# A transformer layer on eight cores: the residual rows are added in the linear stage, and the first twelve weighted sums come two row tiles after their scores

### Which function is being tuned?

```python
x = encoding
encR = x @ R                                        # [4096, 1024]
A = softmax(encR @ x.T + causal_mask)               # row by row
y1 = layernorm(x + A @ x)
h = gelu(bitlinear(y1, W1, b1))                     # W1 4096 x 1024
out = layernorm(y1 + bitlinear(h, W2, b2))          # W2 1024 x 4096

def bitlinear(x, W, b):
    w_scale = clip(mean(abs(W)), EPS)               # one scale for the whole matrix
    Wq = clip(round(W / w_scale), -1, 1) * w_scale
    x_scale = clip(max(abs(x), axis=-1), EPS)       # one scale per row
    xq = clip(round(x * 127 / x_scale), -128, 127) * x_scale / 127
    return xq @ Wq.T + b
```

### What was edited?

The residual row tiles are no longer read in the attention stage. ScalarE (instead of VectorE) scales pav by the reciprocal row sum into one of two buffers, which is stored; in the linear stage each row tile is read back together with its row tile of enc, and VectorE adds them (ysum) there; the row sums, squares and variance of the first layernorm follow there too, tile by tile (square_first on ScalarE, variance, rstd_first on GpSimd).

The weight chunks get six buffers in the first phase and four later instead of five and three. The last six chunks summed of W1 stay in their buffers until they are made ternary, as do the last four of W2, so that 118 chunk reads remain of 128. The sums begin at row tile 4 instead of 2, and the middle phase at 15 instead of 14. ScalarE no longer writes absolute values back over the chunk, and takes its sums after the row tile's pav.

The weighted sums of tiles 0 to 10 follow the scores of the tile after next; from tile 11 on they follow the next tile's as before. The transposes of the encoding are issued at other row tiles.

```diff
-NY = 8
+NY = 6
...
-W_STEPS = [("sum", n) for n in range(32)]
-for _n in range(32):
-    W_STEPS += [("quant", _n), ("sum", 32 + _n)]
-W_STEPS += [("quant", 32 + _n) for _n in range(32)]
-W_PHASES = [(2, 12, 0, 32), (14, 20, 32, 96), (22, 26, 96, 128)]
-W_SLOT = [n % 5 if n < 32 else n % 3 for n in range(NL)]
...
+    loads, steps = [], []
+    count = {"sum": 0, "quant": 0}
+    def load(chunk, slot):
+        loads.append(Chunk(chunk, slot))
+        return loads[-1]
+    def step(kind, c):
+        c.readers.append((kind, count[kind], len(steps)))
+        steps.append((kind, count[kind], c))
+        count[kind] += 1
+    rows = []
+    for n in range(32):
+        rows.append(load(n, n % 6))
+        step("sum", rows[-1])
+    stay = {c.slot: c for c in rows[26:]}
+    todo = list(range(26))
+    for slot in (4, 5):
+        step("quant", stay[slot])
+    sums = list(range(32, 64))
+    k = 0
+    for slot in range(4):
+        step("quant", stay[slot])
+        step("sum", load(sums.pop(0), slot))
+    while todo:
+        step("quant", load(todo.pop(0), k % 4))
+        k += 1
+        if len(sums) > 4:
+            step("sum", load(sums.pop(0), k % 4))
+            k += 1
+    rows = []
+    while sums:
+        rows.append(load(sums.pop(0), k % 4))
+        step("sum", rows[-1])
+        k += 1
+    for c in rows:
+        step("quant", c)
+    for n in range(32, 60):
+        step("quant", load(n, k % 4))
+        k += 1
+    return loads, steps
+W_LOADS, W_STEPS = weight_plan()
+W_QCHUNK = [c.chunk for kind, _, c in W_STEPS if kind == "quant"]
+W_PREV = []
+_last = {}
+for _c in W_LOADS:
+    W_PREV.append(_last.get(_c.slot, [None])[-1])
+    _last.setdefault(_c.slot, []).append(_c)
+    _c.nth = len(_last[_c.slot])
+W_MIXED = 32 + 64
+W_PHASES = [(4, 13, 0, 32), (15, 20, 32, W_MIXED), (22, 26, W_MIXED, 128)]
+SCALE_AT = (15, 22)
...
-T_UPTO = [6, 8, 9, 10, 11, 12, 14, 16, 18, 20, 21] + [min(22 + o, NT) for o in range(22)]
...
+T_UPTO = [4, 4, 6, 8, 9, 10, 12, 12, 15, 18, 20, 20, 21, 22, 24, 24, 25, 26, 28, 28, 29, 30] + [NT] * 11
...
+LAG2 = 12
+AV_AT = [[o - 2] if 2 <= o < LAG2 else [o - 2, o - 1] if o == LAG2 else [o - 1] if o > LAG2 else []
+         for o in range(NT + 1)]
...
-        def eres(sl):
+        def ost(sl):
...
         def wslot(sl):
-            if sl < 3:
-                return med[:, 31744 + 2048 * sl:31744 + 2048 * (sl + 1)].bitcast(F32)
-            return big[:, 28672 + 2048 * (sl - 3):28672 + 2048 * (sl - 2)].bitcast(F32)
+            if sl < 4:
+                return med[:, 29696 + 2048 * sl:29696 + 2048 * (sl + 1)].bitcast(F32)
+            return big[:, 28672 + 2048 * (sl - 4):28672 + 2048 * (sl - 3)].bitcast(F32)
...
         def y1t(sl):
-            if sl < 3:
+            if sl < 2:
                 return wslot(sl)
-            if sl < 6:
-                return eres(sl - 3)
-            return med[:, 19456 + 2048 * (sl - 6):19456 + 2048 * (sl - 5)].bitcast(F32)
+            if sl < 5:
+                return med[:, 19456 + 2048 * (sl - 2):19456 + 2048 * (sl - 1)].bitcast(F32)
+            return ost(0)
+        def xin(sl):
+            return wslot(2 + sl) if sl < 2 else ost(1)
...
-                if o >= 1:
-                    qi, j = ORDER[o - 1], (o - 1) % 3
-                    q.wait_ge(s_avfree, o)
-                    q.dma_start(y1pre_h[128 * qi:128 * (qi + 1), :], eres(j)).then_inc(s_y1st[j], 16)
-                if o == NT - 1:
-                    xq_transp(0)
+                for a in AV_AT[o]:
+                    qi, j = ORDER[a], a % 2
+                    q.wait_ge(s_avfree, a + 1)
+                    q.dma_start(y1pre_h[128 * qi:128 * (qi + 1), :], ost(j)).then_inc(s_ost[j], 16)
...
-            def eres_load(o):
-                q.dma_start(eres(o % 3), enc[128 * ORDER[o]:128 * (ORDER[o] + 1), :]).then_inc(
-                    s_eres[o % 3], 16)
...
             def w_loads(o):
-                while seen["ld"] < NL:
+                while seen["ld"] < len(W_LOADS):
                     n = seen["ld"]
-                    p = wr.prev[n]
+                    c, p = W_LOADS[n], W_PREV[n]
                     if p is not None:
-                        if p >= w_due(o):
+                        kind, j, at_step = p.readers[-1]
+                        if at_step >= w_due(o):
                             break
-                        kind, c = W_STEPS[p]
                         if kind == "sum":
-                            q.wait_ge(s_wabs, w_index("sum", c) + 1)
+                            q.wait_ge(s_wabs, j + 1)
                         else:
-                            w_stores(w_index("quant", c) + 1)
-                    if n in (3, 4):
+                            w_stores(j + 1)
+                    if n in (4, 5):
                         q.wait_ge(s_rcv, 8)
                         q.wait_ge(s_rca, 8)
-                    q.dma_start(wslot(W_SLOT[n]), w_src(W_STEPS[n][1])).then_inc(s_wld[W_SLOT[n]], 16)
+                    q.dma_start(wslot(c.slot), w_src(c.chunk)).then_inc(s_wld[c.slot], 16)
                     seen["ld"] += 1
             def y1_load(k):
-                q.wait_ge(s_y1st[k % 3], 16 * (k // 3 + 1))
-                q.dma_start(y1t(k % NY), y1pre_h[128 * ORDER[k]:128 * (ORDER[k] + 1), :]).then_inc(
-                    s_y1ld[k % NY], 16)
+                q.wait_ge(s_ost[k % 2], 16 * (k // 2 + 1))
+                rows_of = slice(128 * ORDER[k], 128 * (ORDER[k] + 1))
+                q.dma_start(y1t(k % NY), y1pre_h[rows_of, :]).then_inc(s_y1ld[k % NY], 16)
+                q.dma_start(xin(k % 3), enc[rows_of, :]).then_inc(s_xin[k % 3], 16)
+            def rstd_first(k):
+                q.wait_ge(s_epiA, k + 1)
+                q.tensor_tensor(rstdA[:, k % 4:k % 4 + 1], uA[:, k % 2:k % 2 + 1], nhalf,
+                                ALU.pow).then_inc(s_rstdA, 1)
             q.wait_ge(s_rld[4], 16)
             enc_loads(8)
-            for o in range(3):
-                eres_load(o)
             for o in range(NT + 1):
-                enc_loads(T_UPTO[o] + 5)
                 if o >= 1:
                     w_loads(o)
+                enc_loads(T_UPTO[o] + 5 if o < 11 else T_UPTO[o] + 3)
                 if o == LASTG - 1:
                     w_stores(64)
-                if 2 <= o < NT - 1:
-                    q.wait_ge(s_sqA, o - 1)
-                    q.wait_ge(s_y1st[(o + 1) % 3], 16 * ((o - 2) // 3 + 1))
-                    eres_load(o + 1)
                 if o == LASTG:
                     q.wait_ge(s_ps, ps.index["E", NG - 1, 7] + 1)
                     q.dma_start(b1st, b1r_i[:, :]).then_inc(s_brow, 16)
                     q.dma_start(b2st, b2r_i[:, :]).then_inc(s_brow, 16)
-                    q.wait_ge(s_wq, 64)
-                if o == LASTG + 1:
-                    for k in range(3):
+                    for k in range(2):
                         y1_load(k)
+                if o == NT - 1:
                     q.wait_ge(s_nhalf, 1)
-                    q.wait_ge(s_epiA, LASTG)
-                    q.tensor_tensor(rstdA[:, 0:LASTG], uA[:, 0:LASTG], nhalf, ALU.pow).then_inc(s_rstdA, 1)
+                    rstd_first(0)
             q.wait_ge(*av_done[NT - 1])
             for j in range(3):
@@ -544,37 +602,54 @@
                 q.dma_start(w2pairs(c).rearrange("p (r c) -> p r c", r=4),
                             w2q_h[512 * c:512 * (c + 1), :].rearrange(
                                 "(r p) c -> p r c", r=4, p=128)).then_inc(s_w2[c], 16)
-            q.wait_ge(s_epiA, NT)
-            q.tensor_tensor(rstdA[:, LASTG:NT], uA[:, LASTG:NT], nhalf[:, 0:NT - LASTG],
-                            ALU.pow).then_inc(s_rstdA, 1)
-            for j in range(3):
-                q.wait_ge(s_y1st[j], 16 * ((NT - 1 - j) // 3 + 1))
+            for j in range(2):
+                q.wait_ge(s_ost[j], 16 * (NT // 2))
+            q.wait_ge(*av_done[NT - 1])
+            for k in range(2, 4):
+                if k == 3:
+                    q.wait_ge(s_ysum, 1)
+                y1_load(k)
+            rstd_first(1)
             for i in range(NT + 2):
-                if i + 3 < NT:
-                    k = i + 3
+                if i >= 2:
+                    n = i - 2
+                    q.wait_ge(s_epiB, n + 1)
+                    q.tensor_tensor(rstdB[:, n % 2:n % 2 + 1], uB[:, n % 2:n % 2 + 1], nhalf,
+                                    ALU.pow).then_inc(s_rstdB, 1)
+                if i + 2 < NT:
+                    rstd_first(i + 2)
+                if i >= 2:
...
             def w_sums(lo, hi):
-                for n in range(lo, hi):
-                    kind, c = W_STEPS[n]
+                for kind, j, c in W_STEPS[lo:hi]:
                     if kind == "sum":
-                        sl = W_SLOT[n]
-                        q.wait_ge(s_wld[sl], 16 * (wr.nth[n] + 1))
-                        q.activation(wslot(sl), wslot(sl), AF.Abs,
```

(184 more changed lines are left out.)

28 lines of the change are left out of this document (10 added, 18 removed).

### What did one profiled run look like?

One profiled execution on the slowest core, in us unless ns is written; L12 is line 12 of the kernel. 1 busy time (PEld: TensorE's weight loads), 2 busy tenths in 40 slices (PEclk: granted clock), 3 DMA queues, 4 the chain that ended last, 5 costly groups with the idle time before them and its releaser, 6 DMA issues.

```text
span 1742.5 us, 22698 instructions; the slowest of 8 cores (1712.6 to 1742.5 us)
## 1 busy us (share of the span) xinstructions
PE 1533.2 (88%) x7172; PEld 676.7 (39%) x7172; DVE 879.1 (50%) x2013; ACT 422.8 (24%) x810; POOL 219.0 (13%) x368
## 2 busy tenths in 40 slices
PE   5466698775759999987999999999999999999995
PEld 1123243332324444433444444444444444444442
DVE  2233235434446686244646565656556565656552
ACT  2242333222222132122222222121212121213120
POOL 2111101222221231012000000000000000000000
PEclk8688799887979999998999999999999999999998
DMA  9999999888878698367334343424252524253321
GB/s 239 196 216 206 183 208 203 209 206 204 200 187 213 153 257 166 88 206 206 72 73 97 72 100 69 110 60 112 57 112 58 111 63 106 63 106 67 78 56 49
DMA packets 328838, 236.73 MB, mean 136 GB/s; under 512 B 285520, under 2 KB 285520, under 8 KB 328720
## 3 DMA queue, kind: packets, MB, share of 16 engines
q1 hardware_dynamic: 285104, 89.77, 30.1%
q0 software_dynamic: 41312, 139.22, 29.1%
q10 hardware_dynamic: 2304, 6.29, 1.1%
HBM read 132.97 MB, written 41.94 MB: 100 GB/s over the span
## 4 chain that ended last, share of the span: by engine, by line
PE 69%; DMA 13%; SPq 5%; DVE 4%; issue 4%; ACT 2%; POOL 1%; DVEq 0%; ACTq 0%; POOLq 0%
PE pav L1029 25%; PE bank L1014 25%; PE pav L971 7%; PE bank L950 6%; DMA med<-w1t 5%; PE bank L936 3%; SPq L406 3%; DMA med<-med 3%; DMA med<-w2t 3%; SPq L429 2%; ACT med L602 1%; DMA ones_sb<-ones_i 1%; DMA big<-big 1%; PE bank L1006 1%; DVE med L652 1%
## 5 line engine op out<-in xcount | busy, mean ns | idle before, releaser
L1014 PE MATMUL bank<-big,med 128*128 128x512 fp8e4 x2048 | 455.4, 381 | 0.0
L1029 PE MATMUL pav<-big,med 128*128 128x512 fp8e4 x2048 | 447.2, 379 | 1.7 <-DVE med L818 1.7
L629 ACT ACTIVATE big<-bank,stats 128x512 f32<-128x512 f32 x256 | 176.0, 688 | 690.3 <-PE bank L1014 690.0
L971 PE MATMUL pav<-big,med 128*128 128x512 bf16 x1056 | 254.8, 403 | 94.1 <-DMA med<-med 54.5
L1029 PEld LDWEIGHTS pav<-big,med 128*128 128x128 bf16 x2048 | 200.4, 98 | 243.3 <-issue 1.9
L1014 PEld LDWEIGHTS bank<-big,med 128*128 128x128 bf16 x2048 | 195.6, 98 | 249.0 <-issue 23.7
L950 PE MATMUL bank<-big,med 128*128 128x512 bf16 (+3 forms) x1152 | 240.2, 366 | 29.9 <-DVE med L683 28.4
L772 DVE TENSOR_REDUCE stats<-big 128x1 f32<-128x512 f32 x256 | 169.7, 682 | 100.6 <-ACT big L629 99.8
L971 PEld LDWEIGHTS pav<-big,med 128*128 128x128 bf16 x1056 | 107.3, 103 | 232.8 <-issue 124.7
L950 PEld LDWEIGHTS bank<-big,med 128*128 128x128 bf16 x1152 | 111.4, 100 | 152.4 <-issue 36.5
L818 DVE SCALAR_TENSOR_TENSOR med<-pav,stats,med 128x1024 f32<-128x1024 f32 x32 | 41.1, 1284 | 233.4 <-PE pav L1032 233.4
(11 more groups left out here) (90 smaller groups left out, 876.3 us busy)
## 6 DMA issues: line engine op xcount, KB each, us to landing
med<-w2t POOLq DMA_DIRECT2D x64, 512.0 KB, 5.8
med<-w1t POOLq DMA_DIRECT2D x52, 512.0 KB, 8.8
med<-enc POOLq DMA_DIRECT2D x32, 512.0 KB, 7.9
y1pre_h<-med SPq DMA_DIRECT2D x32, 512.0 KB, 6.2
med<-y1pre_h POOLq DMA_DIRECT2D x32, 512.0 KB, 4.8
out<-med POOLq DMA_DIRECT2D x32, 512.0 KB, 3.0
big<-enc POOLq DMA_DIRECT2D x32, 256.0 KB, 13.1
big<-w1t POOLq DMA_DIRECT2D x12, 512.0 KB, 13.4
```

The source lines that it names most:

```text
L629: q.activation(hbig[:, 512 * sup:512 * (sup + 1)], bank[pf.slot[i, sup]][:, :], AF.Gelu, scale=s1c[:, i % 2:i % 2 + 1]).then_inc(s_g, 1)
L971: mm = t.matmul(pav[:, 512 * hf:512 * (hf + 1)], AT_sb(sl)[:, 128 * (bb % 4):128 * (bb % 4 + 1)], etm(bb)[:, 512 * hf:512 * (hf + 1)], sta ...
L1014: mm = t.matmul(bank[pf.slot[i, sup]][:, :], xf[:, 128 * d:128 * (d + 1)], w1tb(d)[:, 512 * sup:512 * (sup + 1)], start=False, stop=(d == 7))
L1029: t.matmul(pav[:, 512 * hf:512 * (hf + 1)], hf_[:, 128 * c:128 * (c + 1)], w2tb(c)[:, 512 * hf:512 * (hf + 1)], start=(c == 0), stop=False)
```

### How long did it take before?

| | |
|---|---|
| time, median of 3 runs | 1746.49 us (1744.21 to 1748.86) |
| the profiled execution: its own time | 1744.26 us |
| its span (slowest core; all cores 1712.6 to 1742.5) | 1742.5 us |
| TensorE (PE) busy | 1533.2 us, 88% |
| VectorE (DVE) busy | 879.1 us, 50% |
| ScalarE (ACT) busy | 422.8 us, 24% |
| GpSimd (POOL) busy | 219.0 us, 13% |
| TensorE idle for 8 DMA transposes, ahead of the weighted sums (L971), first 800 us | 54.5 us |

### What happened to the run time?

New time over old: 1.011, so slower.

The changed kernel took 1766.61 us (median of 4 runs, 1757.43 to 1871.43; the longest fell into a disturbed state, which the ratio leaves out) against 1745.74 us: a ratio of 1.011, 95% interval 1.0072 to 1.0149. It is slower by some 20 us, where 50 us less were forecast. The profiled execution took 1770.71 us, with a span of 1769.1 us on its slowest core.

A forecast was written before the change was run, and what follows sets the result against it. The prediction took DMA transfers to bind the attention stage from 300 to 540 us and the linear stage to have slack: 1746 us less 60 gained plus 10 at the linear stage's start gives 1696 us, range 1660 to 1735.

The forecast's parts named there:

- The step that the linear stage keeps TensorE busy without a gap and has slack for the added work: Linear stage: no gain possible there; residual reads, a VectorE addition and a ScalarE square per tile fit in slack.
- The step that 16 MB fewer reads, in a stretch that transfers bind, give 60 us: Attention up to about 540 us: about 30 dropped reads, 77 us of moving at 203 GB/s, 60 us counted as gained.
- The step that the later weighted sums help: Attention stage: later weighted sums help with steps waiting for loads; 54.5 us of transpose waits mostly inside the 60 us.
- The step that the 31.3 us of waits for VectorE's epilogue go: Attention, before the weighted sums: TensorE's 31.3 us of waits for VectorE's epilogue are mostly inside the 60 us gain.
- The step that at the hand-over the rows of tiles 2 and 3 stand behind W2's reads, for 10 us: Linear stage's start: rows queue behind 4.2 MB of W2 reads (21 us), VectorE and ScalarE wait, costing TensorE 10 us.
- The sentence on the other side: Whole kernel: single-load chain leaves 15 us gained, hand-over and added steps stall linear stage 30 us: 1761 us; slower 0.12.

### Why was the prediction wrong?

The main cause, stated outright: the change issued the transposes of the encoding at later row tiles, so that TensorE waited for them ahead of its products with R, 63.1 us on the profiled core (15.7 us before) and 80 us on the median of the eight cores (none before); and it put the transpose of the linear stage's first row tile behind the last weighted sum, beside the reads of W2, so that this stage began 22 us later after the last copy of pav. With the transposes of the encoding alone issued as before up to row tile 10, the changed kernel took 1726.75 us (ratio 0.9885 against 1.011); with the first row tile alone prepared earlier its ratio was 1.000; with both it was 0.984.

- **The step that the linear stage keeps TensorE busy without a gap and has slack for the added work.** Right. From 900 to 1500 us TensorE is busy throughout in both traces, though VectorE's busy time rose from 351.3 to 389.1 us and GpSimd's from 43.4 to 95.0 us; from its first matmul the stage took 942.0 us, before 948.1 us.
- **The step that 16 MB fewer reads, in a stretch that transfers bind, give 60 us.** This is the step that failed, as a mechanism: the attention ended 10 us later than before. From 300 to 540 us the DMA engines were 77 to 87% busy, and I took that for the limit. After the change they moved 179 instead of 202.5 GB/s in this stretch, and TensorE was busy 158.0 instead of 166.6 us. From row tile 13 to 21 the changed kernel took 280 us, before 265 us, with fewer weight reads and no residual ones. With the encoding's transposes and the first row tile both put back, the kernel took 1717.57 us, and these row tiles still 276 us: in no run did this stretch become shorter than before, and what was gained lay ahead of it and behind it. The waits read as a chain of single steps on queues that work in order: a chunk is read, summed or made ternary, stored, and only then is its buffer read again. From 300 to 540 us GpSimd stood 183.1 us of the changed kernel (before 177.0 us) for ScalarE's sums and VectorE's ternary steps, while VectorE stood 125.9 us and ScalarE 74.9 us (before 110.9 and 104.5 us) for reads. That this chain sets the pace is argued from the waits and not shown by a run. The Trainium skill's page "Perfetto Trace Analysis" (section What "DMA-bound" means) names three things that bind a DMA-bound kernel: the DMA engines, the issuing sequencer, SBUF reads. The trace of this stretch shows the first two short of full (the engines 63 to 88% busy, SyncE some 78 of 240 us at issuing on the median core); the longest stand of GpSimd at a read, 36.0 us, was a wait for ScalarE.
- **What the prediction left out: the schedule of the encoding transposes.** The diff had it in one line, and I counted bytes instead. In the kernel before, these transposes were issued up to two row tiles earlier than in the changed one. In the changed one each stood on SyncE at the last row tiles before its use, though its read had landed 12 us or more before; when SyncE was held, here for 26.9 us at the issue of three of them, nothing was left in hand, and the third product with R started 30.0 us late. With the earlier schedule that wait was 2.8 us, row tile 9 was done 33 us earlier, and 32 us of it lasted to the end of the attention.
- **The step that the later weighted sums help.** Half right. Their waits for transposes fell from 54.5 to 32.7 us, but what they gave was taken by the waits ahead of the products with R: with a lag of one everywhere, 58.3 and 33.9 us, with the lag of two 32.7 and 63.1 us. Undoing the lag let the attention end 11 us earlier. No run undid it beside the earlier transposes, so what the lag gives there is not shown.
- **The step that the 31.3 us of waits for VectorE's epilogue go.** The wait for the copy of pav fell to 8.0 us, but the copy and the weight sums then share one queue in order. With the sums ahead of the copy the kernel took 1.0238 times the time before; with the copy given back to VectorE the stretch from row tile 13 to 21 took 265 instead of 280 us, yet the attention ended only 4 us earlier. In these two traces the choice costs some 15 us in the middle and gives about as much up to row tile 13.
- **The step that at the hand-over the rows of tiles 2 and 3 stand behind W2's reads, for 10 us.** Right that the reads of W2 cost the hand-over, wrong in what they held, and mis-sized. From the last copy of pav to the end it took 966.1 instead of 950.0 us (medians of the cores), 16 us. What TensorE waited for was not tiles 2 and 3: the first row tile's transpose came behind the last weighted sum and took 22.51 us beside the reads of W2:

```profile
803.74 0.32 SPq L505
804.06 0.04 issue
804.12 0.04 issue
804.16 22.51 DMA med<-med
826.67 0.14 issue
826.81 0.62 PE bank L1097 x4
```

  This is the chain that ended last in the kernel after (start, us, what). When the reads of W2 were made to wait for that transpose, the gap shrank to 6.0 us but the addition for row tile 2 waited 14.6 us and the second row tile 16.1 us: the ratio was 1.0142. Only when the first row tile was ready before and nothing of the first two tiles stood behind those reads did the loss go (952.5 us). The Trainium skill's page "DMA: Bandwidth & Descriptors" (section Issuing engines are not separate DMA queues) says that DMAs run on the same 16 engines and interleave whichever engine started them; the trace agrees: a transpose issued by SyncE took 22.51 us beside eight reads issued by GpSimd, where the 21 transposes of row tiles between 900 and 1500 us landed in 3.2 us (median).
- **The sentence on the other side** (weight steps remain a chain of single loads, the hand-over stalls: 1761 us) came nearest, at 1766.6 us. Its parts were sized otherwise: the attention did not gain 15 us but lost 10 us, and the hand-over cost 16, not 30 us.

What stays open: with both orders altered the gain is 1.6%, some 28 us, not 50. How much of it the dropped reads gave, and how much the later weighted sums, no run separates. In that run row tiles 13 to 21 still took 276 us, against 265 us before the change. Neither the weight phases of before (284 us) nor, by itself, the copy on VectorE (265 us) made it shorter than it had been, so what sets the pace of the weight steps there is not settled. One rival was not run: the schedule of the encoding's transposes was put back only to row tile 10, and between row tiles 13 and 21 TensorE still waited 21 us for them on the median core, where the kernel before waited for none.

### What carries over to other kernels?

A high DMA share in a stretch is traffic, not proof of a limit: before counting saved bytes as saved time, follow one wait of TensorE back through the queues, and see whether it ends at a full DMA engine or at an instruction that stands behind another in order. Compare the time at which each input landed with the time at which the instruction was issued: here that showed at once that the reads were not what the transposes waited for. When a change thins out transfers but also moves the place where other transfers are issued, cost the moved issue first; a schedule with a row tile in hand absorbs a stalled queue, and one that issues at the row tile that needs the data hands each stall on to TensorE. At the border of two stages, whatever the first matmul needs should be issued ahead of the bulk reads of the next stage, and so should what the queue of each engine puts before the second.

### What did the runs show of the hardware?

The issue of a transpose took SyncE the longer the more of GpSimd's DMAs were in flight. For the 224 transposes of the encoding in the changed kernel (28 on each of eight cores) the issue took 1.2 us (median of 75) with no DMA of GpSimd in flight at its start, 3.3 us (56) with two to four, and 11.3 us (7) with nine or more; in the kernel before it was 1.2 us (28), 3.2 us (127) and 7.5 us (16). This is an association read from the traces; what holds the issue they do not show.

The transpose of the linear stage's first row tile took 22.51 us from issue to its release of TensorE beside 4.2 MB of W2 reads, and that of the kernel before's second row tile, also beside them, 10.55 us; between 900 and 1500 us the median of the same transpose is 3.2 us in both kernels:

```profile
med<-med SPq DMA_TRANSPOSE x21, 3.2
```

This is the row of the DMA issues of that stretch (count, median us to landing). Conversely, in the whole kernel with fewer bytes about, the transposes of the encoding landed in 6.0 instead of 9.5 us, and the waits for them on the profiled cores still rose from 15.7 to 63.1 us: landing times told nothing of the waits.
